# Expert weights split beside the values, the last batch's ranks one key group later, a shorter first normalising chain, and the second block's queries loaded over the units' rows

## The diff under test

Four parts. The experts' weights (subtracting row 0, the high part, the low part; four pieces each) are prepared at other steps. The last batch's ranks, slots and what follows come one step later. The first of the three normalising chains has a different algebra with fewer dependent instructions, and the folding of the values' weights stands at the same place in it. The second block's queries get memory of their own right over the units' rows and results, and are loaded when the last unit's transposes are done, no longer after all results are stored; the address changes also shift which batch of scatters each early chunk of the ring waits for.

```diff
+        with ExitStack() as shared:
+            ew0 = sb("ew0", [P, E * D], F32, shared, "right")
+        with ExitStack() as shared:
+            xr = sb("xr", [P, XBUF, UT, D], F32, shared, "right")
+            y_sb0 = sb("y_sb0", [P, UT, D], F32, shared, "right")
+        xq.append((sb("xq_hi1", [P, KD, GW], F32R, ctx, "right"), sb("xq_lo1", [P, KD, GW], F32R, ctx, "right")))
+        sb("behind_queries", [P, E * D - 2 * KD * GW], F32, ffn, "right")
...
-        ew0 = sb("ew0", [P, E * D], F32, phase12, "right")
...
+            if unit is nc.vector:
+                unit.tensor_tensor(half_diff, even, odd, ALU.subtract)
+                step.count(unit.tensor_tensor(v, stats[:, tiles, 2], stats[:, tiles, 5], ALU.add))
+                unit.tensor_tensor(twice_mean, even, odd, ALU.add)
+                unit.memset(x_all[:, tiles, 0:1], 1.0)
+                step.wait()
+                unit.scalar_tensor_tensor(half_diff, half_diff, 0.25, half_diff, ALU.mult, ALU.mult)
+                step.wait_for(unit.tensor_scalar(v, v, 1.0 / D, EPS, ALU.mult, ALU.add))
+                step.wait_for(unit.tensor_tensor(v, v, half_diff, ALU.add))
+                unit.tensor_scalar(half_diff, v, -0.5, None, ALU.mult)
+                step.wait_for(unit.tensor_scalar(r.bitcast(I32), v.bitcast(I32), -0.5, RSQRT_MAGIC, ALU.mult, ALU.add))
+                if beside:
+                    beside()
+                for _ in range(3):
+                    step.wait_for(unit.tensor_tensor(g, r, r, ALU.mult))
+                    step.wait_for(unit.tensor_tensor(g, g, half_diff, ALU.mult))
+                    step.wait_for(unit.scalar_tensor_tensor(r, g, 1.5, r, ALU.add, ALU.mult))
+                step.wait_for(unit.tensor_tensor(g, twice_mean, r, ALU.mult))
+                unit.tensor_scalar(shift[:, tiles], g, -0.5, None, ALU.mult).then_inc(ln_done[part], 1)
+                return
...
-            ENDS_STEP = NG + 3
+            RANKS = {BEND[b] + (2 if b == len(BATCHES) - 1 else 1): b for b in range(1, len(BATCHES))}
+            ENDS_STEP = NG + 4
+            DIFFS, HIGHS, LOWS = ((6, 7, 9, 11), (8, 10, 12, 13), (12, 13, 14, 15))
...
-                    if f - 1 in BEND[1:]:
-                        ranks(BEND.index(f - 1))
+                    if f in RANKS:
+                        ranks(RANKS[f])
...
-                    if f - NG - 2 in range(len(EW_PARTS)):
-                        expert_high(f - NG - 2)
+                    if f in HIGHS:
+                        expert_high(HIGHS.index(f))
...
-                    if f - 1 in BEND[1:]:
-                        slots(BEND.index(f - 1))
+                    if f in RANKS:
+                        slots(RANKS[f])
...
-                    if f - NG - 1 in range(len(EW_PARTS)):
-                        expert_diff(f - NG - 1)
-                    if f - NG - 4 in range(len(EW_PARTS)):
-                        expert_low(f - NG - 4)
+                    if f in DIFFS:
+                        expert_diff(DIFFS.index(f))
+                    if f in LOWS:
+                        expert_low(LOWS.index(f))
...
-                    if 3 <= s:
-                        rows_gone(min(s - 3, 2))
+                    rows_gone(batch_of(KPC * s + KPC - 1))
...
+                    sp.wait_ge(t_ready, NU)
+                    load_queries(sp, 1)
                     for par in range(2):
                         sp.wait_ge(y_stored[par], 16 * ((NU + 1 - par) // 2))
                     sp.wait_ge(y_out, NU)
-                    load_queries(sp, 1)
...
+                            if s == RING - 1:
+                                for par in range(2):
+                                    dve.wait_ge(y_stored[par], 16 * ((NU + 1 - par) // 2))
```

More of the change, by code:

```diff
@@ L232, in layer_norm_terms @@
             step.wait_for(unit.tensor_scalar(r.bitcast(I32), v.bitcast(I32), -0.5, RSQRT_MAGIC, ALU.mult, ALU.add))
-            if beside:
-                beside()
             for _ in range(3):
@@ L537, in _ @@
                         split_k(f - NG)
-                    if f - NG - 2 in range(len(EW_PARTS)):
-                        expert_high(f - NG - 2)
-                    if f - 2 in BEND:
-                        gate_exp(BEND.index(f - 2))
+                    if f in HIGHS:
+                        expert_high(HIGHS.index(f))
+                    if f - 1 in BEND[:1]:
+                        gate_exp(0)
+                    if f - 1 in RANKS:
+                        gate_exp(RANKS[f - 1])
             @block.vector
@@ L656, in _ @@
                         split_k(f - NG)
-                    if f - 1 in BEND[1:]:
-                        logit_diffs(BEND.index(f - 1))
+                    if f in RANKS:
+                        logit_diffs(RANKS[f])
                     if f == A_STEP + 1:
@@ L661, in _ @@
                         nc.vector.tensor_tensor(a_lo[:], ps_a[:], a_hi[:].bitcast(F32), ALU.subtract).then_inc(a_low, 1)
-                    if f - 3 in BEND:
-                        gate_weights(BEND.index(f - 3))
-                    if f - NG - 1 in range(len(EW_PARTS)):
-                        expert_diff(f - NG - 1)
-                    if f - NG - 4 in range(len(EW_PARTS)):
-                        expert_low(f - NG - 4)
+                    if f - 2 in BEND[:1]:
+                        gate_weights(0)
+                    if f - 2 in RANKS:
+                        gate_weights(RANKS[f - 2])
+                    if f in DIFFS:
+                        expert_diff(DIFFS.index(f))
+                    if f in LOWS:
+                        expert_low(LOWS.index(f))
                     if f == ENDS_STEP + 1:
@@ L682, in build @@
             ps_s = ps("ps_s", [P, 2, KPC, GW], att)
-            xr = sb("xr", [P, XBUF, UT, D], F32, ffn, "right")
             xt2_hi = sb("xt2_hi", [P, 2, KD, UR], F32R, ffn, "right")
             xt2_lo = sb("xt2_lo", [P, 2, KD, UR], F32R, ffn, "right")
-            y_sb = sb("y_sb", [P, 2, UT, D], F32, ffn, "right")
+            y_sb = [y_sb0, sb("y_sb1", [P, UT, D], F32, ffn, "right")]
             ffn_ps = ExitStack()
@@ L816, in evict @@
                     after(act, y_stored[u % 2], 16 * (u // 2))
-                    nc.scalar.copy(y_sb[:, u % 2], ps_y[:, u % 2]).then_inc(y_out, 1)
+                    nc.scalar.copy(y_sb[u % 2][:], ps_y[:, u % 2]).then_inc(y_out, 1)
                 def store_unit(u):
                     act.wait_ge(y_out, u + 1)
-                    act.dma_start(ys_dram[u * UR:(u + 1) * UR, :].rearrange("(p t) d -> p t d", t=UT), y_sb[:, u % 2]
+                    act.dma_start(ys_dram[u * UR:(u + 1) * UR, :].rearrange("(p t) d -> p t d", t=UT), y_sb[u % 2][:]
                                   ).then_inc(y_stored[u % 2], 16)
@@ L902, in rows_gone, with batch_of @@
                     dve.wait_ge(scattered[b], 16 * 2 * GT * BATCHES[b])
+                def batch_of(tile):
+                    return next(b for b, end in enumerate(BEND) if tile < end * GT)
                 for s in range(EARLY):
-                    if 3 <= s:
-                        rows_gone(min(s - 3, 2))
+                    rows_gone(batch_of(KPC * s + KPC - 1))
                     if s < UNITS_FROM:
@@ L913, in _ @@
                     if s == TABLE_STEP:
-                        rows_gone(0)
+                        rows_gone(batch_of(KPC * (s + 1) + KPC - 1))
                         unit_table()
@@ L917, in _ @@
                         if u == 6:
-                            rows_gone(2)
+                            rows_gone(batch_of(KPC * EARLY - 1))
                             result_rows()
@@ L935, in build @@
                 x_in3 = sb("x_in3", [P, 2, D], F32, ph)
-                xq.append((sb("xq_hi1", [P, KD, GW], F32R, ph), sb("xq_lo1", [P, KD, GW], F32R, ph)))
                 top_z = sb("top_z", [P, 2, 1, GW], F32, ph)
```

## What the kernel has to compute

```python
x = L0_attn_x                                   # (1, 4096, 256)
xn = (x - mean) / sqrt(var + 1e-5)
q, k, v = xn @ Wq.T + bq, xn @ Wk.T + bk, xn @ Wv.T + bv
qk = q @ k.T                                    # 4096 x 4096
theta = 0.5 + 0.2*sigmoid(qk) + 0.15*tanh(qk) + 0.1*relu(qk)
s = (softmax(theta) @ v) @ Wo.T + bo
gates = softmax(xn @ gate_w.T + gate_b)         # 8 experts
top_gates, top_idx = top_k(gates, 2)            # each row goes to 2 of the 8 experts
ffn = sum over the two of top_gates * (xn @ expert_w[e].T + expert_b[e])
out = x + s * silu(ffn)
```

## Baseline

| what | value |
|---|---|
| median time | 972.42 us (971.0 to 974.63, 3 runs) |
| the profiled execution's own time | 977.37 us |
| its span in the profile | 975.6 us |
| mean granted TensorE clock, share of full speed | 0.979 |
| busy, share of the span: PE, DVE, ACT, POOL | 94%, 69%, 64%, 73% |
| chain that ended last, by engine | PE 78%, DVE 7%, DMA 7%, ACT 5%, issue 3% |

### One profiled run, no edit

How to read it: one execution, slowest core, us unless ns; L and a number is a source line. 1 busy time by engine, 2 the same in 40 slices (tenths; PEclk the granted TensorE clock), 3 DMA queues, 4 the chain that set the end, 5 groups by cost and what they waited for, 6 DMA issues and landing times.

```text
span 975.6 us, 18613 instructions
## 1 busy us (share of the span) xinstructions
PE 914.2 (94%) x7372; PEld 899.4 (92%) x7372; DVE 670.4 (69%) x866; ACT 627.6 (64%) x777; POOL 714.9 (73%) x430
## 2 busy tenths in 40 slices
PE   4798878997899999999999999999999999999987
PEld 3788778886899999999999999999999999999977
DVE  7666684434676767777777767776767776767775
ACT  3563345553776767677777777776767676767763
POOL 2766720000898999999898989898989899999931
PEclk9798989998999999999999999999999999999999
DMA  9766547673011111102010101010101111110101
GB/s 314 269 230 197 175 132 240 217 242 105 7 38 34 34 33 34 53 14 60 12 55 22 50 23 44 23 44 28 39 28 40 31 35 34 33 34 11 39 27 34
DMA packets 53863, 75.92 MB, mean 78 GB/s; under 512 B 6034, under 2 KB 35219, under 8 KB 53395
## 3 DMA queue, kind: packets, MB, share of 16 engines
q1 hardware_dynamic: 41728, 47.72, 16.0%
q0 software_dynamic: 6144, 16.79, 5.5%
q10 hardware_dynamic: 5906, 10.24, 2.9%
HBM read 39.60 MB, written 35.13 MB: 77 GB/s over the span
## 4 chain that ended last, share of the span: by engine, by line
PE 78%; DVE 7%; DMA 7%; ACT 5%; issue 3%; SPq 0%; ACTq 0%; DVEq 0%
PE ps_s L718 36%; PE ps_o L1017 11%; PE ps_o L1018 11%; PE ps_o L1019 11%; DMA expert_out_scratch<-y_sb 4%; DMA x_all<-in_x 2%; PE ps_y L786 1%; PE ps_v L449 1%; PE ps_v L436 1%; ACT y_sb L817 1%; PE ps_r L461 1%; DVE ring L740 1%; DVE p_lo L1143 1%; ACT th L725 1%; ACT p_hi L1087 1%
## 5 line engine op out<-in xcount | busy, mean ns | idle before, releaser
L1195 POOL TENSOR_TENSOR ring<-ring,top_z 128x1024 f32<-128x1024 f32 x120 | 289.7, 2414 | 114.0 <-ACT top_z L1063 113.0
L1201 POOL TENSOR_TENSOR p_lo<-ring,p_hi 128x1024 fp32r<-128x1024 f32 x118 | 285.1, 2416 | 53.3 <-ACT p_hi L1087 53.3
L718 PE MATMUL ps_s<-xq_hi,k_hi 128*128 128x256 f32 x1008 | 289.1, 287 | 16.8 <-DVE ring L745 10.6
L718 PE MATMUL ps_s<-xq_hi,k_lo 128*128 128x256 f32 x1008 | 287.4, 285 | 0.0
L718 PE MATMUL ps_s<-xq_lo,k_hi 128*128 128x256 f32 x1008 | 287.4, 285 | 0.0
L1017 PE MATMUL ps_o<-vals,p_hi 128*128 128x258 f32 x960 | 273.5, 285 | 3.1 <-DVE p_lo L1143 3.1
L1018 PE MATMUL ps_o<-vals,p_hi 128*128 128x256 f32 x960 | 271.3, 283 | 0.0
L1019 PE MATMUL ps_o<-vals,p_lo 128*128 128x258 f32 x960 | 270.9, 282 | 0.0
L745 DVE SCALAR_TENSOR_TENSOR ring<-ps_s,ring 128x1024 f32<-128x1024 f32 x126 | 153.9, 1221 | 124.5 <-ACT ps_s L729 124.5
L718 PEld LDWEIGHTS ps_s<-xq_hi,k_hi 128*128 128x128 f32 x1008 | 194.9, 193 | 18.2 <-DVE ring L745 11.6
L1087 ACT CAST p_hi<-ring 128x1024 fp32r<-128x1024 f32 x128 | 134.5, 1051 | 107.1 <-PE ps_o L1019 103.7
(11 more groups left out here) (204 smaller groups left out, 1138.4 us busy)
## 6 DMA issues: line engine op xcount, KB each, us to landing
xr<-expert_rows_scratch SPq DMA_DIRECT2D x39, 256.0 KB, 3.2
expert_out_scratch<-y_sb ACTq DMA_DIRECT2D x39, 256.0 KB, 3.2
xn_t_scratch<-k_hi SPq DMA_DIRECT2D x16, 256.0 KB, 3.2
xn_t_scratch<-k_lo SPq DMA_DIRECT2D x16, 256.0 KB, 3.8
xq_hi<-xn_t_scratch SPq DMA_DIRECT2D x16, 256.0 KB, 2.7
xq_lo<-xn_t_scratch SPq DMA_DIRECT2D x16, 256.0 KB, 3.0
x_in<-in_x SPq DMA_DIRECT2D x32, 128.0 KB, 2.1
out_y<-x_in SPq DMA_DIRECT2D x32, 128.0 KB, 1.9
```

The lines of the kernel that those rows point to most:

```text
L718: mm = nc.tensor.matmul(chunk_ps(s)[:, kt, :], left, right, start=n == 0, stop=n == 3 * KD - 1)
L1195: nc.gpsimd.tensor_tensor(ring[d % RING][:], ring[d % RING][:], top_z[:, d // CPB % 2].broadcast_to([P, KPC, GW]), ALU.subtract).then_inc( ...
L1201: nc.gpsimd.tensor_tensor(p_lo[:, e % PBUF], ring[e % RING][:], p_hi[:, e % PBUF].bitcast(F32), ALU.subtract).then_inc(p_lo_done, 1)
```

## Forecast, written ahead of the run

The attention was taken as bound by TensorE, only starting earlier or later. From 972.4 us, 4.4 us for the second block's queries and 0.5 us for the units' start were subtracted: 967.5 us, range 963.5 to 971.0.

## Measured

Run time went up by 0.51%.

| | before | changed |
|---|---|---|
| median of 8 runs each | 972.92 us (969.85 to 975.24) | 979.76 us (974.66 to 980.3) |
| ratio of the times, 95% interval | 1 | 1.0051 (1.0031 to 1.007) |
| the profiled execution's own time, its span | 977.37, 975.6 us | 979.68, 977.9 us |
| chain that ended last: PE, DVE, DMA, ACT, issue | 78, 7, 7, 5, 3% | 83, 8, 3, 4, 2% |

The change made the kernel slower by 0.5%, about 5 us. The profiled execution of the kernel before lies above its own median, so the two spans differ by only 2.3 us; the stages are compared by their marks inside the traces.

What follows compares the result with a forecast made beforehand.

Steps and rivals of the forecast that it cites:

- the queries: Hand-over to the second block of queries: loaded early, its first maximum on VectorE starts 4.4 us sooner, all kept.
- the front: Hand-over at the start of the attention's units: their rows come sooner, at most 1.4 us, counted as 0.5 us.
- the values stage comes later by 1 to 2 us, and fewer slowed scatters give about that back.: Values stage: added pieces delay the third batch's slots and last scatters 1 to 2 us; fewer slowed scatters about offset this.
- The way to the other side: Values stage stretches 6 us or more, moving slots, scatters and units; about 974 us; slower by over 0.5% given 0.07.
- the keys and early chunks end 3 to 5 us sooner.: Keys stage and early chunks before the units: they end some 3 to 5 us sooner.
- the named gains: Keys stage: eight pieces of about 1.2 us leave VectorE, and the ranks wait less; together some 3 to 5 us.
- cap by the scatters: Start of the units: their rows wait for the last scatter, so earlier keys gain at most 1.4 us there.
- The first normalising chain: First normalising chain: not on the path, as the last part's statistics wait for the x transfer; 0 us.

## Looking back

### Why the prediction was wrong

Predicted were 967.5 us (963.5 to 971.0), faster by 4.4 us from the queries and 0.5 us from the front; measured were 979.76 us, slower by 0.5%.

**The main cause: preparing the experts' weights beside the values costs 4 to 5 us.** With that part alone put back the ratio to the kernel before fell from 1.0051 to 0.9997; added alone to the kernel before it gave 1.0044. In the values stage the picks on VectorE are links of the chain: TensorE's ranks, what it does behind them, and the slots of the scatters wait for them. Twelve pieces, eight of 1.2 us on VectorE and four of 1.05 us on ScalarE, stood between them and ahead of the last, which ended at 87.84 us in place of 78.27. Not all of these 9.6 us are the pieces': with the same instructions up to there and the clock at 1.00, not 0.81, from 66 to 84 us it ended at 83.82 us, and at 83.24 with the pieces alone moved. With the pieces back in the keys stage it ended at 78.87 and 79.37 us, so the pieces account for 4 to 5 us of it. The low parts, the four pieces nearest to the last pick, were the larger share by the times: put back alone they brought the ratio to 1.0004.

**The step that failed first: "the values stage comes later by 1 to 2 us, and fewer slowed scatters give about that back."** The prediction followed only the third batch's pick, for the slots of the last 44 scatters, and let VectorE's gaps, with the engine 63 to 68% busy between the later picks of the kernel before, absorb the rest. For that pick the size was about right: with the pieces alone moved it came 1.8 us later and the last scatter was issued 0.3 us later (128.52 us against 128.25). The step left out the last pick. TensorE runs the last ranks and the keys behind it, and work put ahead of it on VectorE delays it, 5.0 us in that kernel. The units start behind the keys and the early scores, so 2.5 us of that reached them.

The way to the other side that the prediction gave 7%, a stretch of 6 us or more by which the third batch's slots, the scatters and the units all move, has the direction and the stretched stage right, but not the path. The third batch's pick came 3.6 us later in the profiled pair. The last scatter came 4.7 us later there (132.93 us), but at 129.03 us with the same instructions and the full clock.

**The other half of the front: "the keys and early chunks end 3 to 5 us sooner."** In the changed kernel the first scores start 6.2 us later, and with the pieces alone moved 2.0 us later. Both of the named gains exist: from the last pick to the keys' last low part it took 30.1 us before, 27.0 with the pieces alone gone from that stage, and 25.6 with the pieces there but the other parts of the change in, the ranks' later step among them; without the pieces as well it was again 25.6 in the execution at full clock. (These are one trace each, and the granted clock during the last ranks was 0.51 and 0.61 in the first two.) They don't add, and the later last pick takes more than either gives. With the weights put back the keys did end 3.9 us sooner than before, but the units' rows still wait for the last scatter: their load was issued at 131.51 us against 131.59, the first transposes started 1.8 us sooner, and the time was that of the kernel before. That cap by the scatters was forecast, at 1.4 us at most.

**The queries: "4.4 us, and all of it should be kept."** The wait went as forecast: from the maximum of the first block's last chunk to that of the second block's first it is 5.53 us in place of 10.22, 4.7 us less. That it would be kept is the second step that failed. TensorE now runs the second block's first scores at once, at full clock, and then sits idle 3.1 us for VectorE's fold, and the scores of the next chunk take 4.59 us in place of about 2.9. The granted clock is 0.51 from 238 to 244 us, the 1.2 GHz level. With 30 matmuls that fill this gap the clock stayed at 1.00 and that chunk's maximum came 4.63 us behind the one before in place of 6.51. This is also what the Trainium skill says in "TensorE: Matmul & The Clock Gate", part 1: the gate has two levels, and what the engine did just before decides which is granted; the trace agrees. Two chunks later the clock falls once more, to 0.50 from 252 to 254 us, and costs another 1.3 us. Such later falls are not tied to the early queries: with the weights alone moved and the queries late, two pairs of these maxima are 5.8 and 5.9 us apart. Before the change the loss lay in the second block's first chunk (5.51 us of scores), beside the wait that the change removed. So by the second block's fifth maximum little is left: it starts 35.65 us behind the start of the last unit's transposes, against 36.31 before. In four other kernels it is 36.12 and 36.37 us with early queries and 36.55 and 35.05 with late ones; only with the gap filled is it 33.28. In time, moving the queries back changed the ratio by 0.0004 with the weights put back and by -0.0014 without, both within the intervals.

**The first normalising chain: 0.** The trace agrees, though no run moved this part alone: VectorE's statistics of the last part, which the chain goes through, start at 18.70 us against 18.64; they wait for the transfer of x.

Not settled: the second batch's pick ended between 44.0 and 45.3 us in the runs with the other parts of the change, against 43.4 and 43.6 without them, ahead of any of the weights' pieces; the first batch's gate weights, which the change computes one step earlier, now stand ahead of that pick (0.7 us), but no run moved them alone. Nor is it settled how much of the changed kernel's time is clock. Its eight executions had mean granted clocks of 0.970 to 0.977, those of the kernel with the gap filled 0.975 to 0.984, and that kernel took a ratio of 1.0008 with the weights' pieces still beside the values. By the second block's fifth maximum the added matmuls account in the trace for 2.3 us of 4.2. Whether the rest is chance, or the other chip on which it ran, no run shows.

### What to carry to other kernels

A busy share below one is not room: before moving work to a stage, find in the chain of waits which instructions on that engine others wait for, all of them and not only the first, and put the work behind the last, not ahead. What a stage wins by losing work counts only as far as the next stage waits for it: here the keys stage was 3 us shorter without the pieces, and with the ranks a step later they cost nothing there. When a wait of TensorE is taken away, look for the next one behind it: here the clock's fall behind a new idle gap took the gain back.

### What the runs showed of the hardware that was not expected

The clock's falls differ between executions of the same instructions. The instructions up to the units are the same in three of the kernels run (the changed one, that with the queries alone put back and that with the added matmuls), and from 66 to 84 us the granted clock was 0.81, 0.83 and 1.00 in them, with the last pick at 87.84, 86.43 and 83.82 us. One profile thus places a mark to some 4 us only, which is most of the effect of this change.

GpSimd's issues of an indirect scatter took 0.96 us as a rule and 1.42 to 1.54 us for many of those beside which VectorE ran a weights' piece (at 77.30, 80.40, 82.14 and 83.88 us in the changed kernel, and most of those from 93.9 to 100.4 us in the kernel before). Not all did: that at 91.24 us in the kernel before took 0.96. The low-part pieces read two tiles in SBUF (`ew_lo<-ew,ew_hi`). That agrees with the Trainium skill, "GPSIMD Engine Reference", section 1, by which GpSimd shares its SBUF interfaces with VectorE and meets contention when VectorE reads two SBUF inputs. Moving the pieces moved this cost along with them; it did not remove it.
